# Reordering the first tile's set-up work, the norms and the product scans of a four-tile kernel, with one more gelu buffer

**Trace summary.** How to read it: one execution, slowest core, us unless ns; L and a number is a source line. 1 busy time by engine, 2 the same in 40 slices (tenths; PEclk the granted TensorE clock), 3 DMA queues, 4 the chain that set the end, 5 groups by cost and what they waited for, 6 DMA issues and landing times.

```text
span 212.5 us, 3144 instructions
## 1 busy us (share of the span) xinstructions
PE 197.8 (93%) x1230; PEld 122.2 (58%) x1230; DVE 136.6 (64%) x199; ACT 139.3 (66%) x131; POOL 135.7 (64%) x123
## 2 busy tenths in 40 slices
PE   5679996997999987999999999999999999999993
PEld 4547742442575953444479954444589844446993
DVE  2986799999469999767996379556081306271022
ACT  2177879619994389993996925984979057639100
POOL 1666798994898896669589904594990015665600
PEclk9999998899999999999999999999999999999999
DMA  5795396400856044900460277100901310000023
GB/s 194 226 342 178 52 264 124 160 0 3 168 112 117 0 148 114 136 0 0 84 117 0 100 126 144 30 0 0 192 8 44 104 52 0 0 0 3 0 94 104
DMA packets 39929, 18.81 MB, mean 88 GB/s; under 512 B 29654, under 2 KB 39660, under 8 KB 39916
## 3 DMA queue, kind: packets, MB, share of 16 engines
q1 hardware_dynamic: 39600, 18.35, 35.6%
q10 hardware_dynamic: 316, 0.27, 0.4%
HBM read 7.09 MB, written 4.19 MB: 53 GB/s over the span
## 4 chain that ended last, share of the span: by engine, by line
PE 68%; ACT 12%; DVE 11%; issue 5%; DMA 2%; ACTq 0%; SPq 0%; DVEq 0%
PE slot L541 22%; PE slot L626 20%; PE slot L640 18%; ACT gelu L476 3%; PE slot L553 3%; PE slot L634 2%; ACT g_hi L457 2%; DVE bn L709 2%; DVE keep L819 2%; DMA rows<-in_L_attn_X_dram 2%; ACT keep L436 2%; DVE x_lo_rows L777 2%; DVE zn L733 1%; ACT L476 1%; PE slot L531 1%
## 5 line engine op out<-in xcount | busy, mean ns | idle before, releaser
L356 POOL TENSOR_TENSOR g_lo<-gelu,g_hi 128x1024 f16<-128x1024 f32 x32 | 75.1, 2371 | 49.0 <-ACT g_hi L457 49.0
L476 ACT ACTIVATE gelu<-slot,par 128x1024 f32<-128x1024 f32 x32 | 35.4, 1112 | 34.3 <-PE slot L626 34.2
L626 PE MATMUL slot<-x_hi,w1T 128*128 128x512 f16 x128 | 39.0, 387 | 5.7 <-ACT gelu L476 4.8
L626 PE MATMUL slot<-x_lo,w1T 128*128 128x512 f16 x128 | 39.0, 387 | 0.0
L640 PE MATMUL slot<-w2T,g_lo 128*128 128x256 f16 x256 | 33.2, 273 | 0.0
L457 ACT CAST g_hi<-gelu 128x1024 f16<-128x1024 f32 x32 | 32.8, 1040 | 0.0
L852 DVE TENSOR_TENSOR rows<-slot,rows 128x512 f32<-128x512 f32 x16 | 10.8, 688 | 29.6 <-PE slot L634 29.6
L640 PE MATMUL slot<-w2T,g_hi 128*128 128x256 f16 x256 | 29.1, 273 | 0.7 <-ACT g_hi L457 0.6
L640 PEld LDWEIGHTS slot<-w2T,g_hi 128*128 128x128 f16 x256 | 24.8, 98 | 5.5 <-ACT g_hi L457 1.5
L640 PEld LDWEIGHTS slot<-w2T,g_lo 128*128 128x128 f16 x256 | 25.0, 98 | 2.8
L626 PEld LDWEIGHTS slot<-x_hi,w1T 128*128 128x128 f16 x128 | 12.4, 99 | 22.0 <-ACT gelu L476 6.3
(11 more groups left out here) (92 smaller groups left out, 250.1 us busy)
## 6 DMA issues: line engine op xcount, KB each, us to landing
out_dram<-rows SPq DMA_DIRECT2D x16, 256.0 KB, 2.1
rows<-in_L_attn_X_dram SPq DMA_DIRECT2D x3, 1024.0 KB, 5.8
rows<-in_L_attn_X_dram SPq DMA_DIRECT2D x4, 256.0 KB, 4.1
g_hi<-in_L_ffn_W_dram SPq DMA_DIRECT2D x1, 1024.0 KB, 5.8
gate<-in_L_ffn_W_dram SPq DMA_DIRECT2D x1, 1024.0 KB, 8.3
gelu<-in_L_attn_Wa_dram ACTq DMA_DIRECT2D x1, 256.0 KB, 3.9
gelu<-in_L_attn_Wb_dram SPq DMA_DIRECT2D x1, 256.0 KB, 6.1
gelu<-in_L_attn_Wc_dram SPq DMA_DIRECT2D x1, 256.0 KB, 6.2
```

Source lines behind the costliest of these rows:

```text
L356: nc.gpsimd.tensor_tensor(g_lo[:, f, :], gelu[:, f % G_BUFFERS, :], g_hi[:, f, :], ALU.subtract).then_inc(g_lo_done, 1)
L476: nc.scalar.activation(gelu[:, f % G_BUFFERS, :], slot[f % 2][:], ACT.Gelu, bias=par[:, B1 + f:B1 + f + 1], scale=1.0 / ROW_SCALE).then_in ...
L626: mm = nc.tensor.matmul(dst[:, c], w1T[:, f, k, :], xs[:, half_subs(half), k, :], start=(k == 0 and n == 0), stop=(k == KB - 1 and n == 1))
```

**Timings so far.**

- Time, median of 3 runs: 214.31 us (213.43 to 214.85)
- Profiled execution: 214.46 us, span 212.5 us, mean granted clock 0.992
- TensorE matmuls: 197.8 us busy, 93% of the span
- VectorE, ScalarE, GpSimd: 136.6, 139.3 and 135.7 us busy
- Chain that ended last: TensorE 68%, ScalarE 12%, VectorE 11%
- TensorE's waits for a gelu (L476): 4.8 us in all, three waits
- TensorE busy, 90 to 191 us: 101.0 of 101.0 us

**Reference program.**

```python
def attn(X, Wa, ba, Wb, bb, Wc, bc, gamma, beta, h0):       # X is the layer norm of x
    Z = layernorm(X) * gamma + beta                          # (4, 1024, 256)
    A = sigmoid(Z @ Wa.T + ba)
    P = cumprod(A, axis=1)
    S = cumsum((Z @ Wb.T + bb) / (P + 1e-8), axis=1)
    return (Z @ Wc.T + bc) * (P * (h0 + S)) + X

def ffn(x, W1, b1, W2, b2):                                  # W1 (1024, 256), W2 (256, 1024)
    h = gelu(x @ ternary(W1).T + b1)                         # ternary: clip(round(w / mean|w|), -1, 1)
    return h @ ternary(W2).T + b2

xn = layernorm(x)
out = x + attn(xn, ...) + ffn(xn, ...)
```

**Change tried.**

- At set-up, ScalarE sums the second weight's magnitudes ahead of the high parts of Wb and Wc, and VectorE multiplies those by beta before ScalarE scales them. The first magnitude mean is taken one step earlier on TensorE, into `slot[1]`; the second, and the beta sums, one step later, behind the turn of the second half of xn.
- VectorE makes the first tile's two product scans one behind the other, with the low parts of both halves of xn and the second scale behind them.
- In the first tile, TensorE's projections of the second half-width (`project_in(0, 1)`, `project_read(0, 1)`) no longer stand together after up block 3, but after blocks 4 and 5.
- VectorE makes the low part of the next tile's z norms directly after its xn, in the first tile too; statistics and moments of tile 2 are split around the decays. `first_norm` and `second_norm` keep their operations.
- Growth and shift of the residual rows are made by GpSimd, without a reciprocal; four gelu buffers become five.

```diff
@@ -23,7 +23,7 @@
 LOG_FLOOR = 2.0**-63
 
 ROUNDER = 1.5 * 2.0**23
-G_BUFFERS = 4
+G_BUFFERS = 5
 PIECES = 4
 
 
@@ -87,7 +87,6 @@
         with_eps = sb("with_eps", [P, TILES, 2, SUBS])
         rsqrts = sb("rsqrts", [P, TILES, 2, SUBS])
         growth = sb("growth", [P, TILES, SUBS])
-        per_growth = sb("per_growth", [P, TILES, SUBS])
         shift = sb("shift", [P, TILES, SUBS])
         minus_half = sb("minus_half", [P, 2, SUBS])
 
@@ -309,24 +308,29 @@
 
                 pool.wait_ge(rsqrts_done, t + 2)
                 pool.wait_ge(moments_done, 4 * t + 8)
-                if t >= 2:
+                if t == 1:
+                    pool.wait_ge(z_turned, 2)
+                else:
                     pool.wait_ge(z_hi_made, t - 1)
                     pool.wait_ge(z_lo_made, t - 1)
-                else:
-                    pool.wait_ge(z_turned, 2)
                 for s in range(SUBS):
                     nc.gpsimd.tensor_scalar(zn[:, s, :], tile_rows(t, s, 1), minus_mean[:, t, s:s + 1],
                                             rsqrts[:, t, 1, s:s + 1], ALU.add, ALU.mult).then_inc(zn_done, 1)
 
             def residuals(t):
 
-                pool.wait_ge(shifts_done, 4 * t + 4)
+                pool.wait_ge(rsqrts_done, t + 2)
+                pool.wait_ge(moments_done, 4 * t + 8)
+                nc.gpsimd.tensor_scalar(growth[:, t, :], rsqrts[:, t, 0, :], 1.0, 1.0, ALU.add, ALU.mult).then_inc(shifts_done, 1)
+                nc.gpsimd.tensor_tensor(shift[:, t, :], minus_mean[:, t, :], rsqrts[:, t, 0, :],
+                                        ALU.mult).then_inc(shifts_done, 1)
+                pool.wait_ge(shifts_done, 2 * t + 2)
                 pool.wait_ge(xn_done, SUBS * t + SUBS)
                 pool.wait_ge(zn_done, SUBS * t + SUBS)
                 for s in range(SUBS):
                     r = tile_rows(t, s, 1)
-                    nc.gpsimd.tensor_scalar(r, r, shift[:, t, s:s + 1], growth[:, t, s:s + 1],
-                                            ALU.add, ALU.mult).then_inc(residual_done, 1)
+                    nc.gpsimd.tensor_scalar(r, r, growth[:, t, s:s + 1], shift[:, t, s:s + 1],
+                                            ALU.mult, ALU.add).then_inc(residual_done, 1)
 
             def first_norm_first():
 
@@ -392,6 +396,9 @@
                 act.wait_ge(proj_turned, n)
                 width = (j1 - j0) * P
                 for k in range(KB):
+                    if n == 2:
+
+                        act.wait_ge(beta_weighted, KB + k + 1)
                     nc.scalar.activation(w_hi[:, k, j0 * P:j1 * P], src[:, k * width:(k + 1) * width], ACT.Copy,
                                          scale=gamma_scaled[:, k:k + 1]).then_inc(proj_hi, 1)
 
@@ -411,8 +418,8 @@
             high_first(0, z_turned, slot[2], z_hi[0], z_hi_first)
             magnitude_sums(0, w1_rows, w1_loaded)
             high_first(1, z_turned, slot[3], z_hi[0], z_hi_first)
+            magnitude_sums(1, w2_rows, w2_loaded)
             high_weights(slot[2], KB, NPROJ, 2)
-            magnitude_sums(1, w2_rows, w2_loaded)
 
             def gates(t):
                 for e in range(KB):
@@ -463,9 +470,10 @@
 
             act.wait_ge(bias_ready, 1)
             gates(0)
-            for h in range(2):
-                high_first(h, x_turned, x_turn_slot[h], x_hi, x_hi_first)
-                log(0, h)
+            high_first(0, x_turned, x_turn_slot[0], x_hi, x_hi_first)
+            log(0, 0)
+            high_first(1, x_turned, x_turn_slot[1], x_hi, x_hi_first)
+            log(0, 1)
             keeps(0)
             for t in range(TILES):
                 for f in range(FB):
@@ -580,25 +588,24 @@
             pe.wait_ge(par_ready, 1)
             pe.wait_ge(z_hi_first, 1)
             project_gates_half(0)
+            average_magnitude(0, slot[1][:, HALF:HALF + 1])
             turn_weights(slot[2], 1, 3)
             pe.wait_ge(z_hi_first, 2)
             pe.wait_ge(z_lo_first, 2)
             sum_beta(slot[3][:, KB:2 * KB], 0, KB)
-            average_magnitude(0, slot[3][:, 0:1])
+            pe.wait_ge(mean_floored, 1)
             project_gates_half(1)
             pe.wait_ge(xn_done, HSUBS)
-            pe.wait_ge(mean_floored, 1)
             pe.wait_ge(bias_ready, 1)
             turn_half(0, xn, x_turn_slot[0], x_turned)
             pe.wait_ge(proj_lo, 2 * KB)
             pe.wait_ge(beta_weighted, 2 * KB)
             project(0, in_slot, KB).then_inc(in_summed, 1)
-            pe.wait_ge(gate_done, 1)
-            sum_beta(slot[0][:, HALF + KB:HALF + NPROJ], KB, NPROJ)
-            average_magnitude(1, slot[0][:, HALF:HALF + 1])
             pe.wait_ge(gate_done, 2)
             pe.wait_ge(xn_done, SUBS)
             turn_half(1, xn, x_turn_slot[1], x_turned)
+            sum_beta(slot[0][:, HALF + KB:HALF + NPROJ], KB, NPROJ)
+            average_magnitude(1, slot[0][:, HALF:HALF + 1])
             pe.wait_ge(x_lo_first, 1)
             project(0, read_slot, 2 * KB).then_inc(read_summed, 1)
 
@@ -669,8 +676,9 @@
                         project_in(t, 0)
                     elif t >= 1 and f == 3:
                         project_read(t, 0)
-                    elif f == (3 if t == 0 else 5):
+                    if f == (4 if t == 0 else 5):
                         project_in(t, 1)
+                    if f == 5:
                         project_read(t, 1)
                 if 1 <= t < TILES - 1:
                     project_gates(t + 1)
@@ -733,18 +741,6 @@
                 nc.vector.tensor_scalar(dst[:, s, :], tile_rows(t, s, 1), minus_mean[:, t, s:s + 1],
                                         rsqrts[:, t, which, s:s + 1], ALU.add, ALU.mult).then_inc(done, 1)
 
-            def shifts(t):
-
-                dve.wait_ge(rsqrts_done, t + 2)
-                nc.vector.tensor_scalar(growth[:, t, :], rsqrts[:, t, 0, :], 1.0, None, ALU.add).then_inc(shifts_done, 1)
-                nc.vector.tensor_tensor(shift[:, t, :], minus_mean[:, t, :], rsqrts[:, t, 0, :],
-                                        ALU.mult).then_inc(shifts_done, 1)
-                dve.wait_ge(shifts_done, 4 * t + 1)
-                nc.vector.reciprocal(per_growth[:, t, :], growth[:, t, :]).then_inc(shifts_done, 1)
-                dve.wait_ge(shifts_done, 4 * t + 3)
-                nc.vector.tensor_tensor(shift[:, t, :], shift[:, t, :], per_growth[:, t, :],
-                                        ALU.mult).then_inc(shifts_done, 1)
-
             def first_norm(t):
                 dve.wait_ge(rsqrts_done, t + 2)
                 if t == 1:
@@ -785,6 +781,8 @@
                 low_rows(x_lo_rows, x_hi_rows, xn, x_hi_made, t, x_lo_turned, 16 * (t - 1), x_lo_made)
 
             def weigh_beta(src, j0, j1):
+                if j0 > 0:
+                    dve.wait_ge(proj_turned, 2)
                 width = (j1 - j0) * P
                 for k in range(KB):
                     nc.vector.tensor_scalar(w_beta[:, k, j0 * P:j1 * P], src[:, k * width:(k + 1) * width],
@@ -871,18 +869,18 @@
             nc.vector.tensor_scalar(par_scaled[:], par[:, PROJ_BIAS:STATE0 + KB], PROJ_SCALE, None,
                                     ALU.mult).then_inc(par_scaled_made, 1)
             low_first(1, z_hi[0], z_lo[0], slot[3], z_hi_first, z_lo_first)
-            scale(0, slot[3][:, 0:1])
+            scale(0, slot[1][:, HALF:HALF + 1])
+            weigh_beta(slot[2], KB, NPROJ)
             bias_of_gate(slot[3][:, KB:2 * KB])
             low_weights(slot[2], KB, NPROJ, KB)
-            weigh_beta(slot[2], KB, NPROJ)
             place_zero(0)
             decay(0, 0)
+            decay(0, 1)
             low_first(0, x_hi, x_lo, x_turn_slot[0], x_hi_first, x_lo_first)
+            low_first(1, x_hi, x_lo, x_turn_slot[1], x_hi_first, x_lo_first)
             scale(1, slot[0][:, HALF:HALF + 1])
-            decay(0, 1)
             dve.wait_ge(par_scaled_made, 1)
             biases_scaled(slot[0][:, HALF + KB:HALF + NPROJ])
-            low_first(1, x_hi, x_lo, x_turn_slot[1], x_hi_first, x_lo_first)
             statistics(1)
             moments(1, 2, 2 * SUBS)
             dve.wait_ge(bias_ready, 2)
@@ -895,10 +893,8 @@
                     read(0, 0)
                 if t + 1 < TILES:
                     first_norm(t + 1)
+                    low_z(t + 1)
                 if t >= 1:
-                    if t + 1 < TILES:
-                        shifts(t + 1)
-                        low_z(t + 1)
                     term(t, 0)
                     advance(t, 0)
                     read(t, 0)
@@ -907,18 +903,18 @@
                 term(t, 1)
                 advance(t, 1)
                 read(t, 1)
-                if t == 0:
-                    low_z(1)
-                    low_x(1)
-                    shifts(0)
-                    shifts(1)
                 if t + 2 < TILES:
                     statistics(t + 2)
+                if t == 0:
+                    low_x(1)
+                elif t + 2 < TILES:
```

(2 more changed lines are left out.)

**Forecast.** The prediction took TensorE to bound the kernel, winnable only before 90 us: 3.9 (first gap and clock) + 1.5 (second gelu wait) + 1.0 (smaller gaps) = 6.4, so 214.3 - 6.4 = 207.9 us, range 205.5 to 211.5.

**Outcome.** The edit saved 1.2% of the run time.

The changed kernel takes 211.09 us (median of 4 runs, 210.95 to 211.98) where the kernel before takes 213.87 in the same comparison: a ratio of 0.9882, with a 95% interval of 0.9852 to 0.9912. That is 2.8 us; 6.4 were forecast. The two profiled executions took 214.46 and 211.22 us.

The account below looks back on a forecast made before the run.

Parts of the forecast that it names:

- TensorE bounds the kernel, only its gaps can be won: TensorE is busy 93% of the span, without a gap from 90 to 191 us; only gaps and slow stretches before count.
- 3.9 us for the first gap and the slow clock behind it: Before the third up block: back-to-back scans start the second 2.5 us earlier, winning the 2.08 us gap plus 1.85 us.
- The clock as a sure loss of 1.85 us: Behind the first gap the granted clock drops; sixteen up matmuls take 5.30 instead of 3.45 us; it should then hold.
- 1.5 us for TensorE's second wait for a gelu: Gap at 52.87 us, ScalarE held by four gelu buffers and high z rows; five buffers and spread projections win 1.5 us.
- xn faster, worth nothing on TensorE by itself: VectorE's xn, starting earlier beside the z norms, frees some 4 us of VectorE but by itself shortens nothing on TensorE.
- GpSimd's extra operations cheap: The extra small operations given to GpSimd cost little; no size was given.
- The way to the other side: Second scale behind both scans delays ternary weight, z norms, gelu subtractions; gain given back, about 215 us; slower by over 1%: 0.04.

**Why the prediction was wrong.**

The main cause of the measured 2.8 us: the time is set by when ScalarE can begin the high z rows of the third tile (the 16-bit high part of its z norms), which stand ahead of the second tile's first gelu, and not by the length of TensorE's gaps in the first tile. Those high z rows began at 80.28 us before and at 76.97 after, 3.31 us earlier, against 3.3 us of span. Before, VectorE and ScalarE led up to them; after, GpSimd does, and ScalarE waits 4.12 us for its z norms. Over eleven profiles that start moved from 80.28 to 73.67 us, and in ten of them the time followed it to within 0.3 us.

- **"TensorE bounds the kernel, only its gaps can be won; 3.9 us for the first gap and the slow clock behind it."** This step failed. What happens there was foretold: the scans stand together, the 2.08 us gap ahead of the third up block is gone, sixteen up matmuls run at full clock. In the kernel before, these sixteen (from 35.70 us, 5.30 us long) also lay on the chain that ended last. But after the change GpSimd's chain, which the same reordering delays, ended last, and how early TensorE arrives no longer counted. With the scans alone put back in the old order, the gap was back at 2.08 us and the kernel took 210.30 us, against 210.43 for the changed kernel measured beside it. That order also brings GpSimd's scale forward by 1.4 us, so the two effects together cancel; the chain that ended last there runs over VectorE and GpSimd, past the up blocks. The gap is not slack in every kernel: with four buffers and the projections together, the kernel took 211.23 us with the scans together and 212.35 with them apart, and in the latter the up blocks behind the gap are on the chain. A gap of the busiest engine is worth something only where it lies on the chain that ends last once the change is made.
- **The clock as a sure loss of 1.85 us.** It comes in some executions only: of seven executions of the kernel before, measured together, those with a mean granted clock of 0.992 took 214.45 to 214.70 us and those with 1.0 took 213.39 to 214.03. Where the 2.08 us gap came back, the two matmuls behind it took 0.61 us in both profiles, not 1.03. After the change the clock fell elsewhere: TensorE idled 1.49 and 0.33 us, and 36 matmuls took 5.77 instead of 4.10 us, a granted clock of 0.76 between 53 and 60 us, between its levels of 1.2 and 2.4 GHz. With only the third tile's moments moved ahead of the second tile's scans, 1.48 and 0.34 us of idle at the same place left it up. What a fall costs depends on its place: in the first tile of the changed kernel at most 0.6 us (210.85 against 210.26 to 210.51), but with the last gelu in a buffer of its own it fell behind the second tile's wait at 80.37 us, and that execution took 211.82 us, where two with the clock up took 210.13 and 210.35.
- **1.5 us for TensorE's second wait for a gelu, by a fifth buffer and spread projections.** That wait went, and one of 1.49 us came a few matmuls later: the last gelu needed the buffer that GpSimd's third subtraction releases, and this took 4.18 instead of 2.13 us beside VectorE's low z rows. With four buffers put back alone the kernel took 211.24 us; with a buffer of its own for the last gelu, 211.09. The term was not won, because GpSimd's last subtraction ended no earlier (63.1 against 63.3 us with the buffer of its own) and its next z norms began only 0.9 us earlier.
- **xn faster, worth nothing on TensorE by itself; GpSimd's extra operations cheap.** The sizes came out in the changed kernel: xn took 5.94 instead of 9.22 us, growth and shift 0.20 us each. The reason given for xn, its earlier start, explains little: it began only 0.4 us earlier, and GpSimd's z norms, beside which it ran, ended 0.6 us later, as a part of the delay below. With the second scale moved ahead of the scans, xn began 2.7 us earlier than before and took 9.23 us again. Nor was growth always cheap: it took 2.24 to 2.26 us in three other orders, where VectorE's low rows of xn ran beside it.
- **The way to the other side: the later second scale delays GpSimd.** This was named, priced at everything or nothing, and left out of the sum, where it was the largest missing term. GpSimd makes the second weight ternary with this scale; that work began at 28.05 instead of 26.64 us, ran beside VectorE's moments, and kept the first gelu low part at 42.35 us although the first gelu's high part was ready at 35.3. With only the second scale moved ahead of the scans, that low part began at 39.04 us and the kernel took 207.88 us, 0.9714 of the kernel before. That this is almost the 207.9 us of the forecast is luck: TensorE still waited 1.71 us for a gelu in the second tile, and the chain ran from the scans over VectorE's moments to GpSimd. A second price was not named: the low z rows, moved directly behind xn, met GpSimd's third subtraction. With most of those rows left out, that subtraction took 2.31 us and the kernel 208.34.
- **What the forecast did not see is where the gain came from.** VectorE's path from the low rows of xn to the second tile's scans lost its shifts and statistics; the scans began at 63.61 instead of 71.41 us. With that order, growth and shift on GpSimd and the new set-up of the weights alone, and scans, buffers and projections as before, the kernel took 212.35 us (0.9928). The rest came with the scans, or with buffers and projections, and not as a sum of the two: either starts the gates of the second tile earlier (at 62.75 or 61.49 us instead of 63.71), and the moments behind them, for which GpSimd idled 2.96 us in that run and 1.33 in the changed kernel. With those moments alone put ahead of the scans, the changed kernel took 209.39 us.

**What to carry to other kernels.**

Before the gaps of the busiest engine are added up, find the last event that another engine must finish before it runs without a gap to the end, and follow the chain to it back through every engine's queue, as it will stand after the change: closing a gap pays only until the next chain ends last. A step that only delays a helper engine belongs in the sum as soon as that engine works without a break. When a scalar gates a helper's long work, take it out of the critical engine's queue first.

**What was not expected of the hardware.**

VectorE and GpSimd held each other up by whole instructions. A gelu subtraction on GpSimd takes 2.13 us and VectorE's low z rows 2.28; beside each other they took 4.18 and 4.22. With 256 instead of 2048 columns the low z rows still took 2.35 us, and operations of VectorE on 128x8 elements took 2.09 and 2.10 us beside a subtraction, against 0.14 to 0.17 alone (timeline of VectorE with the third tile's moments put ahead of the second tile's scans):

```profile
58.73 2.09 DVE L721 TENSOR_TENSOR halves<-bn 128x8 f32<-128x8 f32 x1
60.74 0.16 DVE L722 TENSOR_TENSOR halves<-bn 128x8 f32<-128x8 f32 x1
60.82 2.10 DVE L723 TENSOR_TENSOR halves<-bn 128x8 f32<-128x8 f32 x1
```

The Trainium skill, "SBUF — State Buffer", section "SBUF: two separate sides", says that a VectorE operation with two SBUF inputs and a GpSimd operation that reads SBUF need the same port pair, that the one which starts first holds it for its whole instruction, and that the other "fully blocks". The traces agree: 2.13 + 2.28 = 4.41 us would pass if the two ran in turn, and each showed about 4.2.
